# The first loads of a fused attention and expert kernel: four single tiles on two queues

## What was changed

The load of x's tiles 0 to 1 by SyncE becomes one of tile 0 by SyncE and one of tile 1 by ScalarE; that of tiles 2 to 3 becomes one of tile 2 by SyncE and one of tile 3 by ScalarE. ScalarE's queue now has tile 1, tile 3, v's weights, `col`, `vb_row` and `wrow`, in this order; `col` was first in it. VectorE waits for the two tiles of a chunk one at a time. SyncE's other loads and all arithmetic stay.

```diff
--- before.py
+++ after.py
@@ -279,6 +279,8 @@
         first_steps = sem("first_steps")
         x0_loaded = sem("x0_loaded")
         x2_loaded = sem("x2_loaded")
+        x1_loaded = sem("x1_loaded")
+        x3_loaded = sem("x3_loaded")
         xin_loaded = sem("xin_loaded")
         xres_loaded = sem("xres_loaded")
         x2_stored = sem("x2_stored")
@@ -407,8 +409,8 @@
         @block.sync
         def _(sp):
             uvw_v = uvw.rearrange("(k p) n -> p k n", p=P)
-            sp.dma_start(xin[:, 0:2, :], xh_v[0, 0, :, 0:2, :]).then_inc(x0_loaded, 16)
-            sp.dma_start(xin[:, 2:TH, :], xh_v[0, 0, :, 2:TH, :]).then_inc(x2_loaded, 16)
+            sp.dma_start(xin[:, 0:1, :], xh_v[0, 0, :, 0:1, :]).then_inc(x0_loaded, 16)
+            sp.dma_start(xin[:, 2:3, :], xh_v[0, 0, :, 2:3, :]).then_inc(x2_loaded, 16)
             sp.dma_start(uvw_raw[:, :, 2 * E:], uvw_v[:, :, 2 * E:]).then_inc(uvw_b_loaded, 16)
             sp.dma_start(xin[:, TH:, :], xh_v[0, 1]).then_inc(xin_loaded, 16)
             sp.dma_start(uvw_raw[:, :, 0:E], uvw_v[:, :, 0:E]).then_inc(uvw_u_loaded, 16)
@@ -836,9 +838,11 @@
 
         @block.scalar
         def _(act):
-            act.dma_start(col[:, :], cols).then_inc(col_loaded, 16)
+            act.dma_start(xin[:, 1:2, :], xh_v[0, 0, :, 1:2, :]).then_inc(x1_loaded, 16)
+            act.dma_start(xin[:, 3:TH, :], xh_v[0, 0, :, 3:TH, :]).then_inc(x3_loaded, 16)
             act.dma_start(uvw_raw[:, :, E:2 * E], uvw.rearrange("(k p) n -> p k n", p=P)[:, :, E:2 * E]
                           ).then_inc(uvw_v_loaded, 16)
+            act.dma_start(col[:, :], cols).then_inc(col_loaded, 16)
             act.dma_start(vb_row[:, :], vbias.partition_broadcast(P)).then_inc(vb_loaded, 16)
             act.dma_start(wrow[:, :], w.partition_broadcast(P)).then_inc(w_loaded, 16)
 
@@ -1263,7 +1267,9 @@
 
                 a, b = chunk_tiles[c]
                 if c < 2:
-                    first_raw_stats(a, b).then_inc(first_raw, 1)
+                    first_raw_stats(a, a + 1)
+                    dve.wait_ge((x1_loaded, x3_loaded)[c], 16)
+                    first_raw_stats(a + 1, b).then_inc(first_raw, 1)
                 dve.wait_ge(first_raw, c + 1)
                 for t in range(a, b):
                     last = nc.vector.bn_aggr(mv[:, t, :], raw6[:, t, :])
```

## What the kernel has to compute

```python
# layer 1: gated attention on the normalised x, for each of 4 batches
xn   = layernorm(layernorm(x)) * ln_w + ln_b          # 1024 x 256
uv   = silu(xn @ uv_w.T + uv_b)                       # 1152 columns: u 512, v 512, base 128
q, k = rope(base * gamma[0] + beta[0]), rope(base * gamma[1] + beta[1])
kern = square(relu(q @ k.T / sqrt(128) + bias))       # bias depends on the distance alone
x    = x + layernorm((u * (kern @ v)) @ o_w.T + o_b + shortcut)
# layer 2: a projection, eight experts of 256 -> 1024 -> 256 with gelu, a last projection
x    = x + layernorm(ffn(layernorm(x)))
```

## Baseline

| what | value |
|---|---|
| median of 3 runs | 614.36 us |
| the profiled execution's own time | 614.61 us |
| its span | 612.7 us |
| TensorE busy | 598.7 us (98%) |
| VectorE busy | 511.3 us (83%) |
| ScalarE busy | 388.5 us (63%) |
| GpSimd busy | 298.4 us (49%) |
| granted clock of TensorE, mean | 0.997 of full speed |

### One profiled run, no edit

The page is one execution under the profiler, slowest core; times in us unless marked ns, Lnnn a source line. Parts: engine busy times, 40 slices in busy tenths (PEclk is TensorE's granted clock), DMA queues, the critical chain, the costliest instruction groups (busy, mean ns, idle before and its releaser), DMA issues.

```text
span 612.7 us, 9586 instructions
## 1 busy us (share of the span) xinstructions
PE 598.7 (98%) x2912; PEld 499.9 (82%) x2912; DVE 511.3 (83%) x925; ACT 388.5 (63%) x669; POOL 298.4 (49%) x354
## 2 busy tenths in 40 slices
PE   8999999999999999999999999999999999999995
PEld 7778788878888878888878888878888888888884
DVE  6888987888977878977978868899898989887864
ACT  4783545683546582556584424769797978878653
POOL 4871624874204874204874020776464646443431
PEclk9999999999999999999999999999999999999998
DMA  8202322002322012422015205265856557475303
GB/s 272 62 1 70 104 68 70 0 30 74 104 69 69 2 35 68 110 61 68 0 35 172 54 0 172 71 199 163 219 174 155 175 151 227 134 214 157 128 0 103
DMA packets 73858, 61.90 MB, mean 101 GB/s; under 512 B 28896, under 2 KB 69600, under 8 KB 73824
## 3 DMA queue, kind: packets, MB, share of 16 engines
q1 hardware_dynamic: 73120, 60.55, 33.8%
q10 hardware_dynamic: 704, 0.93, 0.5%
HBM read 46.39 MB, written 15.09 MB: 100 GB/s over the span
## 4 chain that ended last, share of the span: by engine, by line
PE 82%; DVE 8%; POOL 3%; issue 3%; ACT 3%; DMA 1%; DVEq 0%; SPq 0%; ACTq 0%; POOLq 0%
PE A L61 14%; PE A L62 14%; PE A L63 14%; PE W L61 9%; PE W L63 8%; PE W L62 8%; PE A L2023 3%; PE A L2024 3%; PE A L2028 3%; PE W L2063 1%; PE W L2060 1%; PE W L2059 1%; PE A L2033 1%; PE A L2037 1%; PE A L2034 1%
## 5 line engine op out<-in xcount | busy, mean ns | idle before, releaser
L923 ACT ACTIVATE kn_hi<-W 128x512 fp32r<-128x512 f32 x64 | 38.1, 596 | 106.2 <-DVE W L1420 106.1
L61 PE MATMUL A<-kn_hi,v_lo 128*128 128x512 f32 x256 | 99.8, 390 | 1.1 <-DVE o L1336 1.1
L63 PE MATMUL A<-kn_hi,v_hi 128*128 128x512 f32 x256 | 99.7, 389 | 0.0
L62 PE MATMUL A<-kn_lo,v_hi 128*128 128x512 f32 x256 | 99.7, 389 | 0.0
L776 POOL TENSOR_TENSOR w_lo<-w_raw,w_hi 128x512 fp32r<-128x512 f32 x32 | 46.2, 1444 | 53.9 <-ACT w_hi L1140 53.9
L1614 DVE TENSOR_TENSOR h_lo<-h,h_hi 128x512 fp32r<-128x512 f32 x64 | 53.5, 837 | 14.8 <-ACT h L1114 14.3
L1113 ACT ACTIVATE h_hi<-A,b1c 128x512 fp32r<-128x512 f32 x64 | 44.0, 687 | 28.8 <-PE A L63 24.9
L61 PEld LDWEIGHTS A<-kn_hi,v_lo 128*128 128x128 f32 x256 | 48.1, 188 | 11.8 <-issue 1.7
L63 PEld LDWEIGHTS A<-kn_hi,v_hi 128*128 128x128 f32 x256 | 48.1, 188 | 10.1
L62 PEld LDWEIGHTS A<-kn_lo,v_hi 128*128 128x128 f32 x256 | 48.0, 188 | 10.1
L1415 DVE SCALAR_TENSOR_TENSOR kt<-W,bias 128x512 f32<-128x512 f32 x64 | 43.8, 685 | 14.6 <-PE W L63 14.3
(11 more groups left out here) (254 smaller groups left out, 1750.4 us busy)
## 6 DMA issues: line engine op xcount, KB each, us to landing
w_raw<-in_w SPq DMA_DIRECT2D x16, 1024.0 KB, 6.6
xres<-in_x SPq DMA_DIRECT2D x8, 512.0 KB, 3.5
x_dram<-xres SPq DMA_DIRECT2D x8, 512.0 KB, 3.0
xf<-x_dram SPq DMA_DIRECT2D x16, 256.0 KB, 5.4
xr<-x_dram SPq DMA_DIRECT2D x16, 256.0 KB, 7.7
out<-xr SPq DMA_DIRECT2D x14, 256.0 KB, 3.4
xin<-in_x SPq DMA_DIRECT2D x3, 1024.0 KB, 5.3
hats_dram<-xhat SPq DMA_DIRECT2D x6, 512.0 KB, 3.0
```

The source lines that it names most:

```text
L61: nc.tensor.matmul(out, w_lo, x_hi, start=start, stop=False)
L62: nc.tensor.matmul(out, w_hi, x_lo, start=False, stop=False)
L63: return nc.tensor.matmul(out, w_hi, x_hi, start=False, stop=stop)
```

## Timing with the edit

New time over old: 1.0037, so close to no change.

The changed kernel took 616.83 us in the median of 6 runs (615.81 to 617.02), the kernel before, on the same chip, 614.44 us (614.06 to 614.76). The ratio is 1.0037, with a 95% interval of 1.0026 to 1.0049. It is slower by 2.4 us. The span of the profiled execution went from 612.7 to 614.9 us.

A forecast was written before the change was run, and what follows sets the result against it. TensorE, busy for 98% of the span, was taken as the bound, so only its start and first-stage waits could move. Half a microsecond of gain against half of loss summed to 0.0: 614.4 us, range 613.4 to 615.5.

The forecast's parts named there:

- Gain of x's tiles: First stage: tiles 2 and 3 landed at 4.5 us instead of 5.63, first chunk's normalising 0.65 us earlier.
- Cost of v's weights: ScalarE's queue: v's weights, behind 256 KB of x, landed at 7.2 us instead of 6.12; conversion ends at 8.3.
- The passage down the chain: VectorE's split and second chunk's normalising up to 0.8 us later, part taken up before the second chunk's last `xn_lo`.
- The way to slower that the prediction named: First stage: v's weights' 1.1 us delay passes whole through the second chunk, `col` adds tenths: 615.8 us; slower 0.11.
- the part that `col` was to add: ScalarE's queue: the small `col`, now behind v's weights, adds some tenths of a microsecond, within the 615.8 us case.

## Review

### Why the prediction was wrong

The forecast was no change, 614.4 us between 613.4 and 615.5; the kernel became 2.4 us slower (ratio 1.0037, 1.0026 to 1.0049). Two steps failed: v's weights were taken as landed once their bytes had moved, 1 us too early, and their delay was taken to be half absorbed and half paid for by x's earlier tiles, where it passed whole.

**The main cause** is that the load of v's weights (512 KB) lands 2.1 us later, at 8.2 instead of 6.1 us, because, issued behind two tiles of x, it now runs beside SyncE's next loads, base's weights and x's second half, which nobody needs yet. With nothing changed but that SyncE held these loads and its later ones back until v's weights had landed, the weights came at 6.5 us and the kernel took 614.31 us against 614.18. That is all of the loss, within the interval of the ratio (0.9994 to 1.0013). The order changed both queues at once. Before, SyncE's queue still had 512 KB of x in front of base's weights: none of their 256 rows started before 5 us, when 219 rows of v's size were out. After, only two tiles lay in front, and 186 base's rows had started by 5 us against 76 of v's. With one tile of x moved back from ScalarE's queue to SyncE's, nothing held back, v's weights landed at 5.3 us, before base's rows started in number, and the kernel took 614.81 us. The late landing moves the chain of the first stage: ScalarE's conversion of the weights, VectorE's split, the second chunk's normalising, its transposes, and so on to the first score product, at 37.37 us instead of 35.24. The rest of the kernel, TensorE busy for 98% of it, follows: in the profiled executions of all eight kernels the time moved as the first score product did, within about 0.4 us.

**Gain of x's tiles: foreseen too small, and without effect.** I took tiles 2 and 3 as landed at 4.5 us and the first chunk's normalising as 0.65 us earlier. They landed at 4.0 and 4.3 us by the trace, the statistics of the second chunk started at 4.56 and the normalising came 1.1 us earlier, at 5.71 instead of 6.81. It bought nothing here: ScalarE makes the first `xn_hi` only after the conversion of the weights, which was already near the chain before, with 1.2 us between its end at 7.18 and the first `xn_hi` at 8.35. With SyncE's later loads held back the first score product came at 34.83 us, 0.41 us earlier than before the change, but the kernel's time was no better (614.31 against 614.18 us).

**Cost of v's weights: the step that failed.** I let both queues share the rate equally, took the sum of bytes of the kernel before, and had the weights at 7.2 us. They came at 8.2. The sharing and the sum held: by 7.2 us of the trace ScalarE's queue had moved the 0.79 MB of two tiles and v's weights, and SyncE's queue 0.70 MB. From 4 to 6 us both queues moved only 0.46 MB, against 0.71 MB before, but by 7.2 us that was nearly made up (1.53 MB against 1.60). What failed is that I took bytes moved as bytes landed. A load counts as landed when the last of its 16 DMA engines is through, and that was 1.0 us later; in the kernel before the 0.54 MB up to the weights' end were moved by about 5.4 us, with the landing 0.7 us after. An engine that is through with its share goes on to the next load of its queue: 65 of the 128 rows of `col`, which stands behind v's weights, started between 6 and 7 us, while five engines were not through with v's weights until after 8 us. So the queue's sum was complete before the load was. The Trainium skill, page "DMA: Bandwidth & Descriptors", section "Why a DMA increments its semaphore by 16 and not by 1", says that a DMA's engines finish independently and that only the full count means that all has landed; the trace agrees, with eleven engines through by 6.96 us and the last at 8.21.

**What sharing costs.** In the changed kernel SyncE's queue moved 0.53 MB from 4 to 8 us, while v's weights were under way; with these loads held back, ScalarE's queue had moved its 0.79 MB by 5.6 us instead of 7.2, and v's weights came 1.7 us earlier. The Trainium skill, page "DMA: Bandwidth & Descriptors", section "Issuing engines are not separate DMA queues", says that loads issued by either engine run on the same 16 DMA engines and interleave; the runs agree.

**The passage down the chain: the second step that failed.** I had the second chunk's normalising up to 0.8 us later, part of that taken up by ScalarE's work on the first chunk, and set half a microsecond of gain against the rest. The normalising came 1.9 us later (9.93 instead of 8.05), since VectorE works in the order written and the split of v's weights stands ahead of it. The 2.1 us of the landing were still 1.8 at the second chunk's last `xn_lo` and 2.1 at the first score product. Nor could a gain be set against them: x's tiles and v's weights are waits in front of the same work, and the later one sets its start. Some delay can be taken up on the way: with v's weights alone moved behind another load in the kernel before, they came 3.2 us later and the first score product 2.3 us.

**TensorE's clock: not foreseen, a smaller part.** Waiting 3.4 us for the second chunk, TensorE was granted 1.2 GHz from 12 to 15 us, and the transposes on the chain took 1.11 us instead of 0.67, so 0.44 us of the profiled delay is this. With more warm-up matmuls in the gap the clock stayed at 2.4 GHz, and the kernel still took 616.07 us against 614.23 for the one before. In that execution v's weights also landed 0.7 us earlier. With `col` first in the queue again TensorE waited only 2.67 us, the clock stayed at 2.4 GHz, and the first score product came at 36.91 us, 0.46 us before that of the changed kernel, though v's weights were 0.3 us later. So the clock makes the consequence worse by about half a microsecond of the profiled delay. It is not the main cause, and its share of the median isn't shown.

**The way to slower that the prediction named** was the right one, v's weights passing whole through the second chunk, and was priced at 615.8 us. It gave it too small a delay, 1.1 us instead of 2.1, and the chance of slower as 0.11. Of the part that `col` was to add nothing shows: with `col` first in the queue again the kernel took 617.22 us.

**What was not the cause.** Four loads instead of two, and single waits, cost little or nothing: with tile 3 alone given back to SyncE, both still there, the kernel took 614.81 us against 614.18 (ratio 1.0007, 0.9998 to 1.0017). But in that run tile 3 was issued third, at 1.66 us, and landed at 5.7. With all four tiles issued singly by SyncE and ScalarE's queue as before, v's weights were there at 5.5 us, tile 3 only at 8.8, and the kernel took 617.04 us. What counts is the landing of the last piece of a set of 1.05 MB, four tiles and v's weights.

**What stays open.** Why five of the 16 DMA engines brought their share of v's weights over 1 us after the others, and why the engines together moved only 0.18 MB from 4 to 5 us after, with a third of their time unused, and 0.39 MB before. The narrow rows of base's weights (512 bytes) and the loads that copy one row to all partitions are suspects; no run took them away singly. The narrow rows can't be all of it: with all four tiles on SyncE, tile 3 landed at 8.8 us although the rows of base's weights, behind it in its queue, started only after 7 us; beside it ran ScalarE's loads of `vb_row` and `wrow`. In the same way it isn't shown why giving back 128 KB brought v's weights forward by nearly 3 us: 0.5 us of that is their earlier issue, and no run splits the rest between the bytes ahead of them and the neighbours.

### What to carry to other kernels

List what the first useful instruction of each engine needs, and treat those bytes as one set: moving one piece of it forward helps only if the last piece doesn't move back. Look at what runs on the wire beside the set, in the other queue too; loads that nobody needs yet, sharing the DMA engines with the urgent ones, cost 2.4 us here, and holding them back until v's weights had landed gave it back. When estimating a landing from bytes and rate, add the tail of the slowest DMA engine, here 0.7 to 1.0 us. Don't set a gain on one wait against a loss on another in front of the same work: the later landing decides.

### What the runs showed of the hardware that was not expected

The landing of one load depends on its place in the order and on its neighbours, and its size alone says little. Tile 3 of x, 128 KB, landed 4.0 us after its issue as SyncE's third load and 6.7 us after it as its fourth, issued 0.46 us later. v's weights, 512 KB, took between 4.1 and 7.6 us from issue to landing over the eight kernels of this study, which differ only in the order, cut and waits of the first loads and in ten warm-up matmuls. Within one load the 16 DMA engines can end far apart: those of v's weights 0.5 us apart before the change and 2.2 us apart after it.
